# Slot logits: one folded matrix on chip and a bias in the exponential, in place of a rank-32 step for each batch

## The chip, the cores and the metric

The kernel runs on one core of a Trainium2 chip. Its time is the device time of one execution, in microseconds (us), as the median of several runs. Engines are called as in the profile: PE (TensorE), PEld (its weight loads), DVE (VectorE), ACT (ScalarE), POOL (GpSimd), SP (SyncE, which here only issues transfers).

## The reference, cut to what matters

A block with adaptive layer norm over x[16, 256, 128]: gated slot attention, and after it a mixture of 8 experts of which each token takes 2. In the attention, all in float32:

```python
h  = layernorm(x) * (1 + ca) + sa                       # [16, 256, 128]
q, k, v = rope(h @ Wq), rope(h @ Wk), h @ Wv            # 4 heads of 32
sk = clip(h @ sk_w1 @ sk_w2 + sk_b2, -32, 32)           # 128x16, 16x256, 256
sv = clip(h @ sv_w1 @ sv_w2 + sv_b2, -32, 32)           # 4 heads of 64 slots
wk, wv = exp(sk), exp(sv)
zk, zv = cumsum(wk, time), cumsum(wv, time)
S  = causal(q @ k.T);  p = softmax((S @ wk) * scale / zk)
A  = causal((p / zv) @ wv.T);  o = A @ v
x  = x + ga * ((rmsnorm(o) * gnorm_w * silu(h @ Wg)) @ Wo)
```

The change touches only how `exp(sk)` and `exp(sv)` come about.

## The kernel before, in words

Each engine has its own program, and they meet through counted semaphores (`need(engine, name, b)` waits until the producer of `name` has done batch b). The attention is a software pipeline over 16 batches of 256 tokens: `iteration(i)`, i from 0 to 20, holds on each engine a fixed, hand-ordered list of steps, each for the batch `b = i - lag`. The gap from one iteration to the next is about 16 to 17 us. When the pipeline ends, 71 tiles of 128 routed tokens go through the experts (lines 1592 to 1611 on PE, 731 on ACT), and then the two expert outputs of each token are combined.

The steps around the change, for the batch b = i - 3 in iteration i, with the names of the profile:

- ACT line 594 makes `hT` (128 features x 256 tokens) out of the transposed, normalised x in the PSUM bank b3.
- PE lines 1451 and 1452 make q, k and their rotated halves, into the banks b4 and b5. DVE lines 1087 and 1088 read them (`ropemul_rdy`).
- PE line 1495 multiplies `low1` (128 x 32: sk_w1 beside sv_w1) with `hT` into 32 partitions of b3; line 1496 makes the gate's logits with Wg.
- ACT line 687 copies that 32 x 256 block to `lT`. A row of ones in `lT` and a row of biases in `low2` make the bias part of the next product. `low2` (128 partitions, zero outside 33 rows) holds sk_w2 and sv_w2.
- PE line 1534, four matmuls (eight PE instructions in the trace) with `low2` and `lT`, makes the 4 x 128 slot logits of 256 tokens in b4 (sk) and b5 (sv).
- ACT lines 711 and 716 take the exponentials, 128 x 512 each, one instruction a bank, into `wkT` and `wvT`. DVE lines 889 clip them in the next iteration.

In ACT's list, line 687 is followed by two small instructions (692, 694), the copy of A (line 699, 128 x 1536, which waits for PE line 1375), g (705), its exponential (706), then 711, 716, and, as the first step of the next iteration, hT (594) of the next batch. In PE's list, line 1567 waits for that hT, since both use b3; all the rest of the next iteration's PE work stands behind it.

POOL masks S and A (line 397), adds up q and k (446, 455), normalises x (474) and issues the scatters of routed tokens (390), in a fixed order too. DVE chooses the experts in every second iteration, from i = 8 on (lines 906 to 922).

Ahead of the first batch, ACT's DMA queue loads small vectors into the rows of `vec_rows` (lines 574 and 575), `gnorm_w` last, then `wmod` (577). PE line 1388 transposes `vec_rows` when all of them have landed, DVE line 854 copies the result to `vecT`; from there come the modulation (lines 1391 to 1394), and only then the first x-norm and hT. `low1` and the other weights come through SP's queue.

Of the kernel before, what the change touches and what calls it, by code (L numbers as in the profile page):

```python
# [10 lines left out]
ACT = mybir.ActivationFunctionType  # L11
# [10 lines left out]
LOW = 16  # L22
# [24 lines left out]
def build(nc, inp, out):  # L47
# [7 lines left out]
    with ExitStack() as ctx:  # L55
        def sb(name, shape, dt=F32):
            return ctx.enter_context(nc.sbuf_tensor(name, shape, dt))
# [3 lines left out]
        def sem(name):  # L61
# [9 lines left out]
        low1 = sb("low1", [P, 2 * LOW])  # L71
        low2 = sb("low2", [P, 4, P])
        cosT, sinT = sb("cosT", [P, T]), sb("sinT", [P, T])
# [19 lines left out]
        R_LNW, R_LNB, R_RW, R_RB, R_GN, R_C, R_B1 = 0, 8, 16, 17, 18, 32, 48  # L93
        NROW = R_B1 + NE * NC
        GA, GB = 0, 1
# [44 lines left out]
        qT, kT = sb("qT", [P, 2, T]), sb("kT", [P, 2, T])  # L140
        lT = sb("lT", [P, 2, T])
        g_sb, eg = sb("g_sb", [P, 2, T]), sb("eg", [P, 2, T])
# [45 lines left out]

        names = """ld_x0 ld_x ld_qk ld_w ld_c ld_wmod ld_rows ld_ffn ld_b2 set_pool set_dve set_zero low2_ld ld_w1 vec_tp vec_rdy silu_e silu_rdy mod_mm mod_rdy mod_st modb_ld0 modb_ld1 modb_ld2 modb_ld3
            mv1_rdy ve1_rdy rstd1_rdy xn_rdy xT_tp hT_rdy qk_mm ropemul_rdy q_rdy k_rdy v_mm v_rdy glt_mm lT_rdy eg_rdy egc_rdy sigln_rdy sig_rdy gate_rdy  # L190
            skv_mm wkexp_rdy wexp_rdy wkclip_rdy clip_rdy wkT_tp wk_tok_rdy zk_rdy zv_rdy lnz_rdy r0_rdy rz_rdy
# [80 lines left out]
        def _(sp):  # L272
# [34 lines left out]
            sp.wait_ge(S["v_mm"], NB)  # L307
            sp.wait_ge(S["glt_mm"], NB)
            sp.dma_start(w1s[:, :, 0:FF], inp["w1"].rearrange("e p i -> p e i")).then_inc(S["ld_w1"], 16)
# [256 lines left out]
        def _(act):  # L566

            act.wait_ge(S["set_zero"], 1)
            rows = ((R_C, NB, "c"), (R_LNW, NE, "exp_ln_w"), (R_LNB, NE, "exp_ln_b"), (R_B1, NE * NC, "b1"), (R_RW, 1, "router_ln_w"), (R_RB, 1, "router_ln_b"))
            for r, n, name in rows:  # L570
                src = inp[name] if n > 1 else inp[name].unsqueeze(0)
                if name == "b1":
                    src = src.rearrange("e (c p) -> (e c) p", p=P)
                act.dma_start(vec_rows[r:r + n, :], src).then_inc(S["ld_c" if name == "c" else "ld_rows"], 16)
            act.dma_start(vec_rows[R_GN:R_GN + 1, :].rearrange("o (h c) -> o h c", h=H),
                          inp["gnorm_w"].unsqueeze(0).unsqueeze(1).broadcast_to([1, H, HD])).then_inc(S["ld_rows"], 16)
# [4 lines left out]
            nc.scalar.activation(cT[:, 1, :], cT[:, 0, :], ACT.Exp, scale=-1.0).then_inc(S["silu_e"], 1)  # L581
            for n, w2, bias in ((0, "sk_w2", "sk_b2"), (1, "sv_w2", "sv_b2")):
                act.dma_start(low2[n * LOW:(n + 1) * LOW, 2 * n:2 * n + 2, :],
                              inp[w2].rearrange("r (a c) -> r a c", a=2)).then_inc(S["low2_ld"], 16)
                act.dma_start(low2[2 * LOW:2 * LOW + 1, 2 * n:2 * n + 2, :],
                              inp[bias].unsqueeze(0).rearrange("o (a c) -> o a c", a=2)).then_inc(S["low2_ld"], 16)

            def iteration(i):
# [94 lines left out]
                if live(b):  # L683
                    if b == 0:
                        act.wait_ge(S["set_dve"], 1)
                    need(act, "glt_mm", b)
                    nc.scalar.copy(lT[0:2 * LOW, b % 2, :], b3[0:2 * LOW, T:2 * T]).then_inc(S["lT_rdy"], 1)  # L687

# [20 lines left out]
                if live(b):  # L709
                    need(act, "skv_mm", b)  # L710
                    nc.scalar.activation(wkT[:, b % 2, :, :], b4[:].rearrange("p (c n) -> p c n", c=2), ACT.Exp).then_inc(S["wkexp_rdy"], 1)

                b = i - 3
                if live(b):
                    need(act, "skv_mm", b)
                    nc.scalar.activation(wvT[:, b % 4, :, :], b5[:].rearrange("p (c n) -> p c n", c=2), ACT.Exp).then_inc(S["wexp_rdy"], 1)

# [112 lines left out]
        def _(dve):  # L830
            chain = [0]

            def link(ins):
                chain[0] += 1
                ins.then_inc(S["dve_chain"], 1)
                dve.wait_ge(S["dve_chain"], chain[0])
# [8 lines left out]
            nc.vector.memset(first[:], 0.0)  # L845
            nc.vector.memset(low2[:], 0.0).then_inc(S["set_zero"], 1)

            nc.vector.memset(ones[:], 1.0)
            nc.vector.memset(sq[:], 1.0)
            nc.vector.memset(eps_col, EPS)  # L850
            link(nc.vector.memset(lT[:], 0.0))
            nc.vector.memset(lT[2 * LOW:2 * LOW + 1, :, :], 1.0).then_inc(S["set_dve"], 1)
            dve.wait_ge(S["vec_tp"], 1)
# [494 lines left out]
        def _(pe):  # L1348
# [37 lines left out]
            pe.wait_ge(S["ld_c"], 16)  # L1386
            pe.wait_ge(S["ld_rows"], 16 * 6)
            tp(b3[:, 0:P], vec_rows[:], ident[:]).then_inc(S["vec_tp"], 1)
# [6 lines left out]
            pe.wait_ge(S["ld_qk"], 16 * N_QK)  # L1395
            pe.wait_ge(S["set_dve"], 1)
            pe.wait_ge(S["mod_rdy"], 1)
# [14 lines left out]
            def iteration(i):  # L1412
# [359 lines left out]
```

## Time and profile before

| | us |
|---|---|
| median of 3 runs | 486.29 |
| lowest, highest | 486.01, 487.35 |
| the profiled execution | 484.62 |
| its span, first to last instruction | 482.9 |
| busy: PE, DVE, POOL, ACT | 429.2, 389.8, 323.1, 314.8 |

How to read it. Busy times are sums over the whole span. A "wait" in a row of the timeline, in square brackets behind it, is the idle time of that engine just ahead of the instruction, and what ended it. In the chain of waits each piece starts when the one before it has released it; "issue" is time for which the profile shows no wait. Durations of neighbours on one engine overlap a little (a new instruction enters before the old one has drained), so the distance from one start to the next, called pitch here, is what an instruction costs in a full queue. The execution outside the span is 484.62 - 482.9 = 1.7 us.

### The profile page before, as it was taken

How to read it: one execution, taken by the hardware profiler on the slowest of the kernel's cores; microseconds unless marked ns; L12 is line 12 of the kernel's file. 1: busy time of each engine (PE TensorE's matmuls, PEld its weight loads, DVE VectorE, ACT ScalarE, POOL GpSimd, SP SyncE). 2: the span in 40 equal slices, each digit the busy share in tenths (PEclk: the TensorE clock that was granted, in tenths of full speed). 3: DMA queues.
4: the chain of work that ended last, by engine and by line, in shares of the span. 5: the costliest groups of instructions: out<-in, count | busy, mean ns of one | idle time of the engine just before them, and what ended most of it. 6: DMA issues, size and time to landing. Idle time of an engine off the chain costs nothing.

```text
span 482.9 us, 11604 instructions
## 1 busy us (share of the span) xinstructions
PE 429.2 (89%) x3330; PEld 362.7 (75%) x3330; DVE 389.8 (81%) x1111; ACT 314.8 (65%) x813; POOL 323.1 (67%) x388
## 2 busy tenths in 40 slices
PE   3589999999989899899899576799999999999990
PEld 1366777877767677677678455599999999999990
DVE  2679888999999999999999965468778678786485
ACT  1165869887877788688688635565555555555574
POOL 4675865599878878788786425277787556676532
PEclk9999999999999999999999957699999999999996
DMA  6960000000000000000000140126543222227244
GB/s 157 240 169 18 18 16 2 18 7 20 26 12 14 25 12 20 19 25 8 18 25 20 42 164 30 48 77 208 154 111 99 72 69 71 71 70 241 108 148 119
DMA packets 33933, 33.66 MB, mean 70 GB/s; under 512 B 7036, under 2 KB 27680, under 8 KB 33744
## 3 DMA queue, kind: packets, MB, share of 16 engines
q1 hardware_dynamic: 27600, 22.39, 16.8%
q0 software_dynamic: 4320, 9.22, 5.7%
q10 hardware_dynamic: 1952, 1.32, 1.0%
q8 instruction: 29, 0.48, 0.4%
q14 instruction: 32, 0.26, 0.2%
HBM read 20.43 MB, written 12.48 MB: 68 GB/s over the span
## 4 chain that ended last, share of the span: by engine, by line
PE 57%; DVE 29%; ACT 5%; issue 4%; POOL 3%; ACTq 0%; DMA 0%; DVEq 0%; POOLq 0%
PE sa_ps L1601 14%; PE sa_ps L1611 7%; PE bank L1611 6%; PE sa_ps L1375 5%; PE bank L1518 3%; PE bank L1592 2%; PE bank L1534 2%; DVE z L1044 2%; DVE z L1061 2%; PE bank L1451 2%; PE bank L1452 2%; DVE z L1125 2%; DVE rz L1135 2%; DVE wkT L889 1%; DVE mx L1165 1%
## 5 line engine op out<-in xcount | busy, mean ns | idle before, releaser
L731 ACT ACTIVATE work<-sa_ps,work 128x128 f32<-128x128 f32 x284 | 81.3, 369 | 59.0 <-PE sa_ps L1601 57.2
L484 POOL DMA_INDIRECT y_dram<-work,idxr x71 | 71.9, 1013 | 41.5 <-DVE idxr L1192 30.3
L390 POOL DMA_INDIRECT xe_dram<-xrow,slot x64 | 72.0, 1126 | 23.6 <-issue 14.1
L1601 PE MATMUL sa_ps<-work 128*128 128x128 f32 x568 | 78.5, 282 | 0.0
L1601 PEld LDWEIGHTS sa_ps<-work 128*128 128x128 f32 x568 | 69.7, 193 | 0.2 <-DVE work L1199 0.2
L1375 PE MATMUL sa_ps<-Px,wvT 64*128 64x128 f32 (+1 forms) x288 | 42.1, 341 | 5.6 <-DVE Px L1095 5.6
L1375 PEld LDWEIGHTS sa_ps<-Px,wvT 64*128 64x128 f32 x288 | 34.3, 195 | 15.3 <-DVE Px L1095 10.8
L397 POOL TENSOR_SCALAR_AFFINE_SELECT A_sb<-A_sb 128x768 f32<-128x768 f32 (+1 forms) x32 | 19.9, 647 | 30.6 <-ACT A_sb L699 30.4
L1611 PE MATMUL sa_ps<-w2s,work 128*128 x288 | 38.4, 276 | 0.6 <-DVE work L1225 0.6
L1611 PE MATMUL bank<-w2s,work 128*128 x280 | 37.1, 275 | 0.0
L1611 PEld LDWEIGHTS sa_ps<-w2s,work 128*128 128x128 f32 x288 | 35.4, 193 | 0.8 <-issue 0.8
L1611 PEld LDWEIGHTS bank<-w2s,work 128*128 128x128 f32 x280 | 34.1, 192 | 0.0
L1534 PE MATMUL bank<-lT,low 128*128 128x256 f32 x128 | 31.9, 392 | 0.6 <-ACT lT L687 0.6
L1199 DVE COPY work<-work 128x516 f32 x71 | 31.1, 439 | 0.1
L699 ACT COPY A_sb<-sa_ps 128x1536 f32<-128x1536 f32 x16 | 23.1, 1441 | 12.5 <-PE sa_ps L1375 12.5
L474 POOL TENSOR_SCALAR xn<-x_sb,mv,rs 128x128 f32<-128x128 f32 x32 | 30.9, 968 | 0.4 <-POOL rs L431 0.4
L1196 DVE TENSOR_SCALAR work<-bank,bt_sb 128x128 f32<-128x128 f32 x71 | 29.0, 408 | 2.5 <-issue 0.4
L397 POOL TENSOR_SCALAR_AFFINE_SELECT S_sb<-S_sb 128x768 f32<-128x768 f32 (+1 forms) x32 | 19.8, 641 | 15.8 <-ACT S_sb L634 15.8
L1368 PE MATMUL sa_ps<-qT,kT 32*128 32x128 f32 (+1 forms) x288 | 29.7, 327 | 0.2
L1368 PEld LDWEIGHTS sa_ps<-qT,kT 32*128 32x128 f32 x288 | 23.1, 184 | 6.6 <-issue 5.5
L1534 PEld LDWEIGHTS bank<-lT,low 128*128 128x128 f32 x128 | 23.0, 189 | 5.3 <-issue 0.9
L1061 DVE TENSOR_TENSOR_SCAN z<-ones,wvT 128x256 f32<-128x256 f32 x32 | 24.9, 818 | 1.6
(286 smaller groups left out, 1099.1 us busy)
## 6 DMA issues: line engine op xcount, KB each, us to landing
work<-xe_dram SPq DMA_DIRECT2D x71, 69.5 KB
work<-in_w SPq DMA_DIRECT2D x1, 2048.0 KB, 9.7
outf<-outf_dram SPq DMA_DIRECT2D x1, 2048.0 KB, 9.7
xrow<-y_dram SPq DMA_DIRECT2D x4, 512.0 KB, 5.8
out<-x_sb SPq DMA_DIRECT2D x7, 256.0 KB, 2.3
y_dram<-work,idxr POOLq DMA_INDIRECT x71, 2.7
modb<-mod_dram SPq DMA_DIRECT2D x16, 64.0 KB, 2.9
xe_dram<-xrow,slot POOLq DMA_INDIRECT x64, 2.5
```

What stands on the lines that cost most here:

```text
L390: nc.gpsimd.indirect_dma_start(xe_dram, bass.IndirectOffsetOnAxis(slot[:, 4 * batch + column:4 * batch + column + 1], 0), xrow[:, tile, :] ...
L397: last = nc.gpsimd.affine_select(out=blocks, in_=blocks, compare_op=ALU.is_ge, fill=0.0, base=0, pattern=[[0, n] for n in blocks.shape[1:- ...
L474: last = nc.gpsimd.tensor_scalar(xn[:, b % 2, tile, :], x_sb[:, 2 * b + tile, :], mv1[:, b % 4, tile, 0:1], rs1[:, b % 4, tile:tile + 1], ...
L484: nc.gpsimd.indirect_dma_start(y_dram, bass.IndirectOffsetOnAxis(idxr[:, n % RING["scat"]:n % RING["scat"] + 1], 0), y[:, n % RING["scat"] ...
L731: last = nc.scalar.activation(hid[:, n % 2, c, :], up_bank[n % 2][:, c * P:(c + 1) * P], ACT.Gelu, bias=w1c[:, n % 3, FF + c:FF + c + 1])
L1061: last = nc.vector.tensor_tensor_scan(z[:, b % 2, 2 + pair, :], ones[:], wvT[:, b % 4, pair, :], 0.0, ALU.mult, ALU.add)
L1199: nc.vector.tensor_copy(w1c[:, n % 3], w1s[:, bass.ds(e, 1), :].squeeze(1)).then_inc(S["w1c_rdy"], 1)
L1368: return mm(o, kT[d, b % 2, s * P:(s + 1) * P], qT[d, b % 2, t], start=True, stop=True)
L1375: return mm(o, wvT[m, b % 4, h // 2, s * P:(s + 1) * P], Px[m, b % 2, h // 2, t], start=True, stop=True)
L1534: last = mm((b4, b5)[n // 2][:, (n % 2) * T:(n % 2 + 1) * T], low2[:, n, :], lT[:, b % 2, :], start=True, stop=True)
L1601: last = mm(up_bank[n % 2][:, c * P:(c + 1) * P], w1c[:, n % 3, c * P:(c + 1) * P], xgT[:, n % 3, :], start=True, stop=True)
L1611: last = mm(down_bank[n % 2][:, 0:D], hid[:, n % 2, c, :], w2s[:, bass.ds(chosen[n], 1), c, :].squeeze(1), start=c == 0, stop=c == NC - 1)
```

## The change

`low1` is transposed on PE once, multiplied with `low2`, and the product `fold` (128 x 512) is kept. Line 1534 then multiplies `fold` with `hT` itself. The biases are loaded as four more rows of `vec_rows`, arrive in `vecT` with the others, and are given to the exponentials as a bias column. Each such column is one value for each partition, so each 128 x 512 exponential becomes two of 128 x 256.

```diff
-        lT = sb("lT", [P, 2, T])
+        fold1T, fold = sb("fold1T", [2 * LOW, P]), sb("fold", [P, 4, P])
@@ SP
-            sp.wait_ge(S["glt_mm"], NB)
+            sp.wait_ge(S["skv_mm"], NB)
@@ ACT, start
+            for r, name in ((R_LB, "sk_b2"), (R_LB + 2, "sv_b2")):
+                act.dma_start(vec_rows[r:r + 2, :], inp[name].rearrange("(a c) -> a c", a=2)).then_inc(S["ld_rows"], 16)
             act.dma_start(vec_rows[R_GN:R_GN + 1, :]...          # gnorm_w
...
-                act.dma_start(low2[2 * LOW:2 * LOW + 1, 2 * n:2 * n + 2, :],
-                              inp[bias].unsqueeze(0).rearrange("o (a c) -> o a c", a=2)).then_inc(S["low2_ld"], 16)
@@ ACT, iteration
                 if live(b):
                     if b == 0:
-                        act.wait_ge(S["set_dve"], 1)
-                    need(act, "glt_mm", b)
-                    nc.scalar.copy(lT[0:2 * LOW, b % 2, :], b3[0:2 * LOW, T:2 * T]).then_inc(S["lT_rdy"], 1)
+                        act.wait_ge(S["set_dve"], 2)
+                        act.wait_ge(S["fold_mm"], 1)
+                        nc.scalar.copy(fold1T[:], b6[0:2 * LOW, 0:P]).then_inc(S["fold_rdy"], 1)
+                        act.wait_ge(S["fold_mm"], 2)
+                        nc.scalar.copy(fold[:], b6[:].rearrange("p (n m) -> p n m", n=4)).then_inc(S["fold_rdy"], 1)
...
-                    nc.scalar.activation(wkT[:, b % 2, :, :], b4[:].rearrange("p (c n) -> p c n", c=2), ACT.Exp).then_inc(S["wkexp_rdy"], 1)
+                    for pair in range(2):
+                        last = nc.scalar.activation(wkT[:, b % 2, pair, :], b4[:, pair * T:(pair + 1) * T], ACT.Exp, bias=vecT[:, R_LB + pair:R_LB + pair + 1])
+                    last.then_inc(S["wkexp_rdy"], 1)
...                                                            # wvT the same, from b5
@@ DVE, start
-            link(nc.vector.memset(lT[:], 0.0))
-            nc.vector.memset(lT[2 * LOW:2 * LOW + 1, :, :], 1.0).then_inc(S["set_dve"], 1)
@@ PE, start
-            pe.wait_ge(S["ld_rows"], 16 * 6)
+            pe.wait_ge(S["ld_rows"], 16 * 8)
@@ PE, iteration, behind q and k (lines 1451, 1452)
+                    if b == 0:
+                        pe.wait_ge(S["ld_w"], 16 * N_W)
+                        tp(b6[0:2 * LOW, 0:P], low1[:], ident[:]).then_inc(S["fold_mm"], 1)
@@ PE, iteration, ahead of the gate's logits (line 1496)
-                    mm(b3[0:2 * LOW, T:2 * T], low1[:], hT[:, b % 2, :], start=True, stop=True)
+                    if b == 0:
+                        pe.wait_ge(S["low2_ld"], 32)
+                        pe.wait_ge(S["fold_rdy"], 1)
+                        mm(b6[:], fold1T[:], low2[:].rearrange("r n m -> r (n m)"), start=True, stop=True).then_inc(S["fold_mm"], 1)
@@ PE, iteration, the slot logits (line 1534)
-                        pe.wait_ge(S["low2_ld"], 64)
-                    need(pe, "lT_rdy", b)
+                        pe.wait_ge(S["fold_rdy"], 2)
                     need(pe, "ropemul_rdy", b)
                     for n in range(4):
-                        last = mm((b4, b5)[n // 2][:, (n % 2) * T:(n % 2 + 1) * T], low2[:, n, :], lT[:, b % 2, :], start=True, stop=True)
+                        last = mm((b4, b5)[n // 2][:, (n % 2) * T:(n % 2 + 1) * T], fold[:, n, :], hT[:, b % 2, :], start=True, stop=True)
```

## Rows read from the trace of the kernel before

**Rows 1.** The page: busy time of each engine, and the chain's shares by engine.

```profile
PE 429.2 (89%) x3330; PEld 362.7 (75%) x3330; DVE 389.8 (81%) x1111; ACT 314.8 (65%) x813; POOL 323.1 (67%) x388
...
PE 57%; DVE 29%; ACT 5%; issue 4%; POOL 3%; ACTq 0%; DMA 0%; DVEq 0%; POOLq 0%
```

**Rows 2.** The chain of waits, iteration 7: start, duration, what.

```profile
79.40 1.31 issue
...
83.10 0.41 PE bank L1567 x2
...
88.42 0.43 PE bank L1452 x2
...
90.18 0.55 PE bank L1495 x2
90.73 0.63 PE bank L1496 x2
```

**Rows 3.** ACT's timeline, iteration 7: start, duration, engine, line, work, [idle before].

```profile
78.33 0.34 ACT L687 COPY lT<-bank 32x256 f32<-32x256 f32 x1
78.58 0.29 ACT L692 ACTIVATE ln<-mv,eps_col 128x2 f32<-128x2 f32 x1
78.90 0.20 ACT L694 ACTIVATE rs<-ln 128x2 f32<-128x2 f32 x1
79.38 1.44 ACT L699 COPY A_sb<-sa_ps 128x1536 f32<-128x1536 f32 x1 [0.27 <-PE sa_ps L1375]
...
80.98 0.40 ACT L706 ACTIVATE eg<-bank 128x256 f32<-128x256 f32 x1
81.30 0.60 ACT L711 ACTIVATE wkT<-bank 128x512 f32<-128x512 f32 x1
81.80 0.59 ACT L716 ACTIVATE wvT<-bank 128x512 f32<-128x512 f32 x1
82.27 0.57 ACT L594 ACTIVATE hT<-bank,saT,caT 128x256 f32<-128x256 f32 x1
```

**Rows 4.** ACT's timeline, the copy of A in iteration 11.

```profile
145.65 1.44 ACT L699 COPY A_sb<-sa_ps 128x1536 f32<-128x1536 f32 x1 [0.65 <-PE sa_ps L1375]
```

**Rows 5.** The timelines of DVE and POOL at the masks, iterations 11 and 12.

```profile
148.01 0.69 DVE L1165 TENSOR_REDUCE mx<-bank 128x8 f32<-128x512 f32 x1 [0.59 <-PE bank L1542]
148.62 1.17 DVE L889 TENSOR_SCALAR wkT<-wkT 128x512 f32<-128x512 f32 x1
...
148.11 1.24 POOL L397 TENSOR_SCALAR_AFFINE_SELECT A_sb<-A_sb 128x768 f32<-128x768 f32 x2
...
155.72 1.24 POOL L397 TENSOR_SCALAR_AFFINE_SELECT S_sb<-S_sb 128x768 f32<-128x768 f32 x2 [0.65 <-ACT S_sb L634]
...
164.10 1.70 DVE L917 CAST xrow<-topi 128x8 f32<-128x8 uint32 x1
...
164.37 1.24 POOL L397 TENSOR_SCALAR_AFFINE_SELECT A_sb<-A_sb 128x768 f32<-128x768 f32 x2
```

**Rows 6.** The chain of waits in the start, up to the first batch's logits.

```profile
3.47 0.29 ACTq L574
...
4.10 2.06 DMA vec_rows<-in_gnorm_w
...
20.60 0.85 PE bank L1452 x2
21.45 0.56 PE bank L1495 x2
...
23.20 1.97 PE bank L1534 x8
```

**Rows 7.** Timeline of the start: the second batch's hT, and PE behind it.

```profile
26.17 0.57 ACT L594 ACTIVATE hT<-bank,saT,caT 128x256 f32<-128x256 f32 x1
...
27.18 0.66 PE L1443 MATMUL bank<-ident,wkT 128*128 128x128 f32 x4
```

**Rows 8.** A stage: busy time of PE, PEld, DVE, ACT, POOL (instructions), granted clock, DMA share, GB/s.

```profile
280.00:284.00 4.00, 3.36 (x16) 2.67 (x18) 3.90 (x9) 1.93 (x6) 0.96 (x1) 0.50 0.77 280
```

More of the change, by code:

```diff
@@ L71, in build @@
         low1 = sb("low1", [P, 2 * LOW])
-        low2 = sb("low2", [P, 4, P])
+        low2 = sb("low2", [2 * LOW, 4, P])
         cosT, sinT = sb("cosT", [P, T]), sb("sinT", [P, T])
@@ L93, in build @@
         R_LNW, R_LNB, R_RW, R_RB, R_GN, R_C, R_B1 = 0, 8, 16, 17, 18, 32, 48
-        NROW = R_B1 + NE * NC
+        R_LB = R_B1 + NE * NC
+        NROW = R_LB + 4
         GA, GB = 0, 1
@@ L187, in build @@
         nmr = sb("nmr", [P, 2, GROUP])
-        names = """ld_x0 ld_x ld_qk ld_w ld_c ld_wmod ld_rows ld_ffn ld_b2 set_pool set_dve set_zero low2_ld ld_w1 vec_tp vec_rdy silu_e silu_rdy mod_mm mod_rdy mod_st modb_ld0 modb_ld1 modb_ld2 modb_ld3
-            mv1_rdy ve1_rdy rstd1_rdy xn_rdy xT_tp hT_rdy qk_mm ropemul_rdy q_rdy k_rdy v_mm v_rdy glt_mm lT_rdy eg_rdy egc_rdy sigln_rdy sig_rdy gate_rdy
+        names = """ld_x0 ld_x ld_qk ld_w ld_c ld_wmod ld_rows ld_ffn ld_b2 set_pool set_dve low2_ld ld_w1 vec_tp vec_rdy silu_e silu_rdy mod_mm mod_rdy mod_st modb_ld0 modb_ld1 modb_ld2 modb_ld3
+            mv1_rdy ve1_rdy rstd1_rdy xn_rdy xT_tp hT_rdy qk_mm ropemul_rdy q_rdy k_rdy v_mm v_rdy glt_mm fold_mm fold_rdy eg_rdy egc_rdy sigln_rdy sig_rdy gate_rdy
             skv_mm wkexp_rdy wexp_rdy wkclip_rdy clip_rdy wkT_tp wk_tok_rdy zk_rdy zv_rdy lnz_rdy r0_rdy rz_rdy
@@ L566, in _ @@
         def _(act):
-            act.wait_ge(S["set_zero"], 1)
+            act.wait_ge(S["set_dve"], 1)
             rows = ((R_C, NB, "c"), (R_LNW, NE, "exp_ln_w"), (R_LNB, NE, "exp_ln_b"), (R_B1, NE * NC, "b1"), (R_RW, 1, "router_ln_w"), (R_RB, 1, "router_ln_b"))
@@ L581, in _ @@
             nc.scalar.activation(cT[:, 1, :], cT[:, 0, :], ACT.Exp, scale=-1.0).then_inc(S["silu_e"], 1)
-            for n, w2, bias in ((0, "sk_w2", "sk_b2"), (1, "sv_w2", "sv_b2")):
+            for n, w2 in ((0, "sk_w2"), (1, "sv_w2")):
                 act.dma_start(low2[n * LOW:(n + 1) * LOW, 2 * n:2 * n + 2, :],
                               inp[w2].rearrange("r (a c) -> r a c", a=2)).then_inc(S["low2_ld"], 16)
-                act.dma_start(low2[2 * LOW:2 * LOW + 1, 2 * n:2 * n + 2, :],
-                              inp[bias].unsqueeze(0).rearrange("o (a c) -> o a c", a=2)).then_inc(S["low2_ld"], 16)
             def iteration(i):
@@ L715, in iteration @@
                     need(act, "skv_mm", b)
-                    nc.scalar.activation(wvT[:, b % 4, :, :], b5[:].rearrange("p (c n) -> p c n", c=2), ACT.Exp).then_inc(S["wexp_rdy"], 1)
+                    for pair in range(2):
+                        last = nc.scalar.activation(wvT[:, b % 4, pair, :], b5[:, pair * T:(pair + 1) * T], ACT.Exp, bias=vecT[:, R_LB + 2 + pair:R_LB + 3 + pair])
+                    last.then_inc(S["wexp_rdy"], 1)
             act.wait_ge(S["set_route"], 2)
@@ L845, in _ @@
             nc.vector.memset(first[:], 0.0)
-            nc.vector.memset(low2[:], 0.0).then_inc(S["set_zero"], 1)
+            nc.vector.memset(low2[:], 0.0).then_inc(S["set_dve"], 1)
             nc.vector.memset(ones[:], 1.0)
             nc.vector.memset(sq[:], 1.0)
-            nc.vector.memset(eps_col, EPS)
-            link(nc.vector.memset(lT[:], 0.0))
-            nc.vector.memset(lT[2 * LOW:2 * LOW + 1, :, :], 1.0).then_inc(S["set_dve"], 1)
+            nc.vector.memset(eps_col, EPS).then_inc(S["set_dve"], 1)
             dve.wait_ge(S["vec_tp"], 1)
@@ L1395, in _ @@
             pe.wait_ge(S["ld_qk"], 16 * N_QK)
-            pe.wait_ge(S["set_dve"], 1)
+            pe.wait_ge(S["set_dve"], 2)
             pe.wait_ge(S["mod_rdy"], 1)
```

## The prediction

> **What bounds the kernel now.** I read the page first. PE is busy 429.2 of 482.9 us and holds 57% of the chain that ended last [rows 1]. Taken as an average this says that each PE instruction removed is time won: one matmul with `low1` less in each of 16 batches. So I went on to the chain in order of time, and counted where line 1495 stands on it: at 21.45 us (iteration 3), and in iterations 6, 7, 8, 9, 11, 13 and 15, seven times after the start; one of them is in [rows 2]. In the other nine batches PE waits later for something that `low1` doesn't move.
>
> Then I followed the loop in which those seven stand. In iteration 7 PE ends line 1375; ACT copies A (the "issue" piece of 1.31), then g, its exponential, the exponentials of sk and sv, and hT; only then may PE start line 1567 at 83.10, and all its work up to line 1495 (0.55), 1496 (0.63) and the next 1375 follows [rows 2, 3]. So the loop runs once through PE and once through the very ACT instructions that the change splits.
>
> From iteration 9 on the loop takes two iterations, and in the even one the chain names DVE. ACT's and POOL's timelines show what is behind it. POOL's mask of A stands at 164.37 and ends at 165.61; DVE's cast of 128x8, line 917, starts at 164.10 and lasts 1.70 us, until that mask is over; the clip at 148.62 lasts 1.17 us and ends 0.4 us behind the end of the mask at 149.35 [rows 5].  DVE thus runs up against POOL's mask in every one of these iterations, and POOL's row of work up to the mask begins with the mask of S, which waited 0.65 us for ACT's copy of S [rows 5], which again stands behind hT and line 1567.
>
> The Trainium skill has this as a rule: in "GPSIMD Engine Reference", section Key points, POOL shares its SBUF interfaces with DVE, and contends with DVE instructions in a two-port mode or with two SBUF inputs. The trace agrees (1.70 us for eight elements a partition). By that rule an earlier DVE gains nothing ahead of the mask; without it, the 0.59 us that DVE waits at 148.01 would be open to win.
>
> **The change part by part.** All sums are against the profiled execution, 484.62 us (span 482.9 and 1.7 around it), which lies 1.67 us below the median of 486.29; I add the same sum to the median.
>
> *PE, each batch.* Line 1495 goes: 0.55 us on the chain. Line 1496 behind it takes 0.63 where the same kind (128x128 weights, 256 columns, two instructions) takes 0.43 in line 1452 [rows 2]; the weight load after a 128x32 one seems not to be taken ahead. I expect that 0.20 to go too: 0.75 us, bounds 0.55 and 0.75. Line 1534 keeps its four matmuls and their size.
>
> *ACT, each batch, ahead of the copy of A.* Line 687 goes, pitch 78.58 - 78.33 = 0.25 us [rows 3]. The copy of A waited only 0.27 us for PE in iteration 7 [rows 3] (8, 10, 12, 14 and 16 are alike) and 0.65 in 11 [rows 4] (also 6, 9, 13, 15, where line 692 waits for DVE, so that the 0.25 doesn't help). With PE earlier by 0.75, the copy is earlier by 0.27 + 0.25 = 0.52 us in iterations 7 and 8, and by 0.65 in 6, 9, 11, 13 and 15. The rest of PE's gain is a new wait of PE at line 1567.
>
> *ACT, each batch, behind it.* Two exponentials of 128x512 with pitches 81.80 - 81.30 = 0.50 and 82.27 - 81.80 = 0.47, 0.97 together [rows 3], become four of 128x256. The pitch of such a one without bias is 81.30 - 80.98 = 0.32 [rows 3]. The bias column costs something: line 692, with one, takes 0.29, its neighbour 694, without, 0.20 [rows 3]; 0.08 to 0.09 each. So 4 x 0.40 = 1.60, which is 0.63 us more than 0.97. Bounds: the bias free, 4 x 0.32 - 0.97 = 0.31; the bias as dear as scale and bias of hT together, 0.57 against 0.40 [rows 3], 4 x 0.49 - 0.97 = 0.99. I take 0.63, since 692 and 694 are the pair that differs in the bias alone, as near as the trace has it.
>
> The Trainium skill, "ScalarE: Activation LUTs", section What ACT_TABLE_LOAD costs, gives an ACTIVATE 186 ns and 0.833 ns a column, about 93 ns more for each pointer operand, and an overlap of 93 ns. By it four cost 1.60 and the two old ones 1.04: 0.56 us more. It speaks against this change as the rows do; with 0.56 the sum below would be 0.5 us less.
>
> *Sum over the loops.* Iteration 6: -0.65 + 0.63 = -0.02. Iterations 7 and 8: 2 x (-0.52 + 0.63) = +0.22. Iterations 9, 11, 13, 15: 4 x (-0.65 + 0.63) = -0.08. Together +0.1 us. With 0.31 for the split it is -2.1, with 0.99 it is +2.6. In even iterations from 10 on the low1 matmul is off the loop (PE waited 1.1 us at line 1431 in iteration 12), and in 16 to 18 POOL's row of scatters leads, which isn't touched.
>
> *The start, vectors.* Two more transfers are issued ahead of `gnorm_w` on ACT's queue. Two such issues take 4.10 - 3.47 = 0.63 us [rows 6]. `gnorm_w` is the last to land and its landing is on the chain [rows 6]: with a little for the longer rows, +0.64 us, and all up to hT follows. Bounds 0.5 and 0.9. The two issues removed (line 585) stood in front of nothing urgent, as ACT next waits for the first transpose; the two memsets of `lT` had slack of over 2 us. `wmod` is issued 0.64 later too, but the vectors it meets are as late.
>
> *The start, fold.* Before: from 21.45 through lines 1495 and 1496 and ACT's line 687 PE comes to 1534 at 23.20 [rows 6]. After: the transpose, 0.55 less half the columns (0.22), 0.33, to 21.78; ACT's copy of 32x128, 0.25 and a hand-over, to 22.10; the matmul of 512 columns, twice 0.43 and some 0.1 to start, from 22.19 to 23.15; ACT's copy of 128x512, about the 0.60 of line 711 [rows 3], to 23.77; PE starts 1534 at 23.86. That is +0.66. Behind it come the four exponentials and hT of the next batch (before at 26.17 to 26.74), now to 27.99; PE's line 1443, which started at 27.18 [rows 7] and a little later by the chain, needs it, so that PE is 0.79 late. Bounds: 0.5 (the matmul hides something) and 1.7 (the new matmul runs at half clock, as line 1452 does until 21.45, 0.85 for 0.43 [rows 6, 2]). Nothing covers it: up to 44 us the chain goes on from ACT's line 645 through DVE, with no wait in it that could take up 1 us.
>
> *At no cost.* The wait of the `w1` load on skv_mm in place of glt_mm: the load also waits for the last S product, which comes later in PE's list. The wait for the weights in iteration 3: DVE's use of the same weights at 16.8 us shows that they have landed. Nothing new is queued behind either.
>
> Sum: 0.64 + 0.79 + 0.1 = 1.5 us slower: 486.1 for the profiled execution, 487.8 for the median. The kernel's measurement can't tell less than about 0.3%, 1.46 us, from no change, so the forecast stands on that border.
>
> **The rivals.**
>
> *A, PE's saving counts in full.* The seven places give 7 x 0.75 = 5.3 us, if ACT's split is hidden and line 1567 is released by something else than hT. For it: the chain does hold those places, and PE is 89% busy. Against: PE waited 0.3 us for hT at line 1567 in each such iteration already. It gives 486.29 - 5.3 + 1.4 = 482.4. It decides if PE isn't idle at line 1567 after the change.
>
> *B, DVE escapes the mask.* The removed wait of 0.59 in iterations 9, 11, 13, 15 lets the clip or the cast run ahead of POOL's mask, and 0.3 to 0.6 us of each is kept: 1.2 to 2.4 us, hence 485.4 to 486.6. Against: the cast was held although it began 0.27 us ahead of the mask's start.
>
> *C, the split at its upper bound, with the late start.* +2.6 and 0.9 + 1.7 make 491.5; half way there, 489.6, is already likelier.
>
> *D, the clock.* PE stands idle from 275.9 to 280.6 us, and behind that the granted clock is 0.50 (1.2 GHz), with PE busy for 3.36 of 4 us [rows 8]; at full clock that work would take half, 1.7 us less. If the fall or the rise comes one such stage earlier or later with the shifted times, 1.7 us are lost or won: 486.1 or 489.5. Nothing in the change says which.
>
> **How the numbers follow.** The forecast with its own range, 485.7 to 489.3 (the split from 0.4 to 0.85), has 0.62. A has 0.12, B 0.12, C 0.08, D the remaining 0.06. Faster by over 0.3% (below 484.8) holds A's 0.12, and 0.08 for B or D's good side together with a cheap split. Within 0.3% (to 487.75) holds a little under half of the forecast's case and most of B: 0.37. Slower: the rest of the forecast's case, C and half of D, 0.43. The range for 8 in 10 goes from 484.4 to 489.8; it leaves out A and the far end of C.
>
> **What would show it right or wrong.** Right: line 1388 about 0.6 us later; line 1534 of the first batch about 1.3 us later than 23.20; four exponentials with pitches near 0.40; line 699 waiting less than 0.27 in iteration 7's place; PE's idle time ahead of line 1567 grown from 0.3 to about 1 us; the time from one iteration to the next in iterations 6 to 8 still 15.8 to 16.0 us and two iterations later on still 33.8 to 34.0. Wrong: pairs of iterations under 33.3 us, the clip of wkT near 0.4 us in iterations 11 and 13, or pitches of the exponentials near 0.3.

## The result, and the profile after

The changed kernel takes 492.55 us (median of 4 runs, 490.88 to 495.51), the kernel before 486.50 on the same chip (486.01 to 487.35). The ratio is 1.0129, interval [1.0075, 1.0183]: slower by 6.1 us, where 1.5 was forecast and 489.8 was the end of the range. The direction was right, the size wrong. Slow runs (3 of 10 of e3, 1 of 10 of e10, 2 of 6 of e11 and, of the kernel before, one beside each group of variants) are left out of the ratios and intervals but not of the medians below, and the profiled execution of e3 is one of them.

The page of the kernel after: busy time by engine, and the shares of the chain that ended last.

```profile
PE 420.8 (86%) x3301; PEld 362.0 (74%) x3301; DVE 388.1 (79%) x1109; ACT 319.1 (65%) x831; POOL 324.1 (66%) x388
...
PE 57%; DVE 26%; ACT 7%; issue 5%; POOL 3%; DMA 1%; ACTq 1%; DVEq 0%; POOLq 0%
```

Against [rows 1] PE is busy 8.4 us less, and the span is 489.1 us where it was 482.9. So PE's work did go, and PE stood idle instead. The grouped lines of PE over the whole span (line, operation, count, then busy us, mean ns, then idle us ahead of it and what ended that) say where. Before:

```profile
L1375 PE MATMUL sa_ps<-Px,wvT 64*128 64x128 f32 (+1 forms) x288 | 42.1, 341 | 5.6 <-DVE Px L1095 5.6
L1567 PE MATMUL bank<-ident,xn 128*128 128x128 f32 x30 | 6.4, 298 | 3.9 <-ACT hT L594 3.8
```

After, the same two groups:

```profile
L1380 PE MATMUL sa_ps<-Px,wvT 64*128 64x128 f32 (+1 forms) x288 | 41.6, 339 | 13.2 <-DVE Px L1100 13.1
L1577 PE MATMUL bank<-ident,xn 128*128 128x128 f32 x30 | 6.2, 288 | 9.5 <-ACT hT L595 9.4
```

PE waits 7.6 us more for `Px`, the operand of its second group of reads, and 5.6 us more for hT. That is 13.2 us, against 16 x 0.75 = 12 us that I expected PE to lose in work. The forecast knew the second wait (line 1567). It did not see the first.

Where these waits for `Px` stand says more than their sum. In the kernel before there are two: 0.90 us at 44.45 (iteration 5) and 4.66 us at 280.64, and none in the iterations between them. In the kernel after PE waits for `Px` in every iteration from 5 to 18, from iteration 6 on 0.34 to 0.78 us each time, and 4.65 us behind them.

How the wait for `Px` comes about shows in the chain of waits of the kernel after, iteration 13 (start, duration, what):

```profile
178.18 0.43 PE bank L1456 x2
...
179.48 0.43 PE bank L1457 x2
...
180.93 0.41 DVE rot L1092
181.34 0.33 DVE rot L1093
181.67 0.33 DVE rot L1092
182.00 0.33 DVE rot L1093
182.33 0.61 DVE Px L1100
182.94 0.04 issue
182.99 1.57 PE sa_ps L1380 x11
```

The timelines of DVE and PE at the same place of the kernel before, and of PE in the kernel after:

```profile
174.78 0.68 DVE L1095 SCALAR_TENSOR_TENSOR Px<-bank,rz 128x512 f32<-128x512 f32 x1
175.52 1.57 PE L1375 MATMUL sa_ps<-Px,wvT 64*128 64x256 f32 x12
...
182.99 1.24 PE L1380 MATMUL sa_ps<-Px,wvT 64*128 64x256 f32 x9 [0.71 <-DVE Px L1100]
```

`Px` needs nothing that PE made lately, but in DVE's program it stands behind the four rotary products, and those need PE's q and k. `low1`'s matmul stood behind q and k on PE, beside these DVE instructions. Before, DVE's `Px` took from 174.78 to 175.46 and PE's reads began at 175.52, right behind line 1496, with no idle time noted. PE came to the reads just as `Px` was done. Two chains of equal length met there, and the change shortened one.

The time from one slot-logits group to the next (starts of line 1534, of 1544 and its like) tells what each stage pays. A "step" is the mean of iterations 6 to 8; a "pair" is 11 to 13 and 13 to 15.

```
kernel                     step    pairs          median us
before                     15.84   33.80  33.80   486.29
after                      16.00   34.27  34.28   492.55
split alone (e4)           16.33   34.27  34.25   489.45
low1 kept (e1)             16.32   34.26  34.26   488.75
whole exponentials (e3)    15.51   33.77  34.17   486.69
Px first (e10)             16.06   33.51  34.04   485.44
hT first (e9)              15.27   33.52  34.18   484.94
both first (e12)           15.33   *      34.04   482.72
and mended start (e11)     15.33   33.34  *      481.98
before, Px first (b10)     15.84   33.76  33.75   484.68
before, both first (b11)   15.55   *      33.45   483.83
```

The star is a pair with a stretch at half clock in it. Steps and pairs are of one execution each. The 492.55 of the second row stands beside 486.50, which is the first row with a fourth run; the others come from three chips: those of e1 and e3 stand beside 483.90 for the kernel before, e4, e9 and e10 beside 484.32, e11, e12, b10 and b11 beside 485.65. Compare ratios, not microseconds.

The start costs more than forecast as well. PE's timeline in the start of the kernel after:

```profile
21.47 1.06 PE L1457 MATMUL bank<-hT,Wkr 128*128 128x256 f32 x2
22.32 0.42 PE L1461 MATMUL bank<-ident,low 128*32 128x128 f32 x1
23.24 2.04 PE L1506 MATMUL bank<-low,fold1T 32*128 32x512 f32 x2 [0.49 <-ACT fold1T L688]
25.21 1.22 PE L1507 MATMUL bank<-hT,Wg 128*128 128x256 f32 x2
26.23 2.95 PE L1544 MATMUL bank<-hT,fold 128*128 128x256 f32 x8
```

The chain over the same time ends line 1457 at 22.53, where [rows 6] have 21.45: 1.08 us late with the vectors, not 0.64. What ends last there is no longer `gnorm_w`:

```profile
5.44 3.75 DMA wmod<-in_wmod
```

`wmod` is issued behind the two new transfers, and is the longer one. Then the speed of PE. The profile notes a granted clock of 1.00 throughout the start of both kernels, so it has to be read from the durations: a pair of instructions like that of line 1457 takes 1.06 us here and 0.59 later. Before, PE was at full speed by 21.45 (0.56 for line 1495 [rows 6]); here lines 1506 and 1507 and part of 1544 still run at half speed, and the product of the factors takes 2.04 us instead of some 0.96. PE's next stage (line 1448) begins at 31.39, where line 1443 began at 27.18 [rows 7]: 4.2 us late where I had 1.43.

Last, two stretches of the attention loops run at half clock, in which the kernel before has none. The windows of the kernel after (columns as in [rows 8]):

```profile
142.00:144.00 2.00, 2.00 (x9) 1.82 (x9) 1.97 (x4) 1.49 (x4) 1.73 (x3) 0.50 0.00 0
244.00:246.00 2.00, 2.00 (x10) 1.77 (x9) 2.00 (x4) 0.90 (x2) 1.42 (x2) 0.50 0.00 0
```

They reach from 141.0 to 144.4 and from 243.4 to 250.2. PE's last two waits ahead of the first are 0.79 and 1.06 us, ahead of the second 0.79 and 0.76; the kernel before, whose waits are 0.31 and 1.09 us at the place of the first and 0.31 and 0.91 at that of the second, stays at 1.00 there. The iterations that hold them are 2.0 and 2.9 us longer than their like in the kernel before. By iteration 18 the logits start at 274.14 instead of 263.13, 11.0 late: 4.2 from the start, some 2.7 from the loops and some 4.1 from these stretches (an estimate from the starts of the logits). Some 4.8 of it come back behind, where up to 320 us the kernel before runs some 27 us at half clock and this one 14. The span is 6.2 us longer in the end.

### The profile page after: what moved, and what is told of

Read it like the earlier page. It is cut to its first block, busy times and chain, and to the rows that moved or that the text cites. A ratio compares the mean times of both kernels' runs of the same rounds, so it can differ in the third digit from the quotient of the medians.

```text
span 489.1 us, 11548 instructions
## 1 busy us (share of the span) xinstructions
PE 420.8 (86%) x3301; PEld 362.0 (74%) x3301; DVE 388.1 (79%) x1109; ACT 319.1 (65%) x831; POOL 324.1 (66%) x388
## 4 chain that ended last, share of the span: by engine, by line
PE 57%; DVE 26%; ACT 7%; issue 5%; POOL 3%; DMA 1%; ACTq 1%; DVEq 0%; POOLq 0%
PE sa_ps L1611 13%; PE sa_ps L1621 7%; PE bank L1621 6%; PE sa_ps L1380 6%; PE bank L1529 3%; PE bank L1456 2%; PE bank L1457 2%; PE bank L1602 2%; DVE rot L1093 2%; DVE Px L1100 2%; PE bank L1544 2%; PE sa_ps L1373 2%; PE bank L1586 2%; DVE rot L1092 2%; DVE z L1130 1%
## 5 line engine op out<-in xcount | busy, mean ns | idle before, releaser
L1611 PE MATMUL sa_ps<-work 128*128 128x128 f32 x568 | 77.4, 279 | 0.0
L1380 PE MATMUL sa_ps<-Px,wvT 64*128 64x128 f32 (+1 forms) x288 | 41.6, 339 | 13.2 <-DVE Px L1100 13.1
L1544 PE MATMUL bank<-hT,fold 128*128 128x256 f32 x128 | 32.9, 401 | 0.0
L1544 PEld LDWEIGHTS bank<-hT,fold 128*128 128x128 f32 x128 | 23.9, 196 | 4.9 <-ACT fold L690 0.2
L1529 PE MATMUL bank<-S_sb,wk_tok 128*64 128x256 f32 (+1 forms) x256 | 25.6, 345 | 0.0
```

The lines of the kernel that those rows point to most:

```text
L1380: return mm(o, wvT[m, b % 4, h // 2, s * P:(s + 1) * P], Px[m, b % 2, h // 2, t], start=True, stop=True)
L1529: last = mm(b7[half * M:(half + 1) * M, pair * T + ch * P:(pair + 1) * T], wk_tok[:, b % 2, ch, h * M:(h + 1) * M], causal_part(S_sb, h, c ...
L1611: last = mm(up_bank[n % 2][:, c * P:(c + 1) * P], w1c[:, n % 3, c * P:(c + 1) * P], xgT[:, n % 3, :], start=True, stop=True)
```

## The experiments

The theories were: **S**, the split exponentials alone make the loss; **P**, PE's saving is lost because `Px` is late on DVE; **G**, the half-clock stretches, brought on by PE's new waits, are a cost of their own.

**c1_after** is the changed kernel again, on the chip of e1, e2 and e3.

> The changed kernel once more, on the chip of the three others of this call. Theory G (clock): it is about 6 us slower than before, and somewhere between 35 and 270 us its trace shows the granted clock at 0.50 for 3 to 8 us behind an idle time of PE, though not at the same place each time. Rival S (the split exponential alone): the same time every run, without such stretches in this trace.

Measured: 490.33, ratio 1.0137 [1.0052, 1.0222]; starts of the logits within 0.33 us of those of the first execution up to 132 us. Ahead of 275 us there is one half-clock stretch (242.9 to 246.3) instead of two: the place and number of them belong to the execution, the 16.00 and 34.3 to the kernel.

**e1_keep_low1** puts the removed matmul back; its result is unused.

```diff
+                    mm(b3[0:2 * LOW, T:2 * T], low1[:], hT[:, b % 2, :], start=True, stop=True)
                     mm(b3[:, 0:T], Wg[:], hT[:, b % 2, :], start=True, stop=True).then_inc(S["glt_mm"], 1)
```

> The changed kernel with the low1 matmul of each batch (line 1495 of before) put back; its result is read by nobody. PE has the work of before again, ACT the split of after. Theory G: no stretch at half clock in iterations 4 to 18; each of the seven loops that hold low1 is now longer by the split, about 0.5 us, so the last slot logits start at 263.1 + 4.2 (start) + 3.6 = about 271 us against 274.1 in the changed kernel, and the kernel is 1 to 4 us faster than it although PE does more. Rival S: the matmul returns 0.55 to 0.75 us to each of seven loops, so the kernel is 3 to 5 us slower than the changed one, 495 to 498 us.

Measured: 488.75, 1.0133 [1.0033, 1.0233]; step 16.32, pair 34.26. Removing the matmul is worth 0.32 us a step in iterations 6 to 8, and nothing (34.27 against 34.26) in the pairs. Its waits:

```profile
L1380 PE MATMUL sa_ps<-Px,wvT 64*128 64x128 f32 (+1 forms) x288 | 41.4, 338 | 5.6 <-DVE Px L1100 5.5
L1578 PE MATMUL bank<-ident,xn 128*128 128x128 f32 x30 | 6.2, 289 | 9.4 <-ACT hT L595 9.3
```

With the matmul back the wait for `Px` is at 5.6 again, that of the kernel before, and none of it stands in the loops (0.91 us at 46.27, 4.64 at 286.85). So in the pairs the matmul and the wait for `Px` are the same time, spent in one way or the other. A half-clock stretch stayed (240.5 to 243.9), although PE had its work back: G predicted none. The medians decide nothing here: 488.75 is 1.6 us under that of c1_after, inside the 1 to 4 that G named but not clear of noise, and S as it was written down (495 to 498) missed.

**e2_filler** has three dummy matmuls of 128x128 ahead of PE's wait for hT.

```diff
                     need(pe, "xn2_rdy", b)
+                    for _ in range(3):
+                        mm(b7[:, T + P:2 * T], ident[:], ident[:], start=True, stop=True)
                     need(pe, "eg_rdy", b + 3)
```

> The changed kernel with three dummy matmuls of 128x128 in each iteration (ident times ident, into unused columns of a free bank) in front of PE's wait for hT (line 1577), where PE is idle for 0.79 us; they take about 0.66 us. Theory G: no half clock in iterations 4 to 18, the last slot logits start at about 269 us, 4 to 6 us faster than the changed kernel, near 487. Rival S: the idle time is only filled, the same as the changed kernel within 1 us; where PE has no idle time there, slower by up to 2 us.

Measured: 491.27, 1.0165 [1.0076, 1.0254]. The wait for hT is gone from PE (0.0 for its line 1579), and there still are half-clock stretches at 50.8 to 54.2 and 142.9 to 146.4. G's remedy missed; S's number, the same as the changed kernel within 1 us, came out (0.9 above c1_after).

**e3_whole** has the two exponentials whole again; the biases are left out.

```diff
-                    for pair in range(2):
-                        last = nc.scalar.activation(wkT[:, b % 2, pair, :], b4[:, pair * T:(pair + 1) * T], ACT.Exp, bias=...)
-                    last.then_inc(S["wkexp_rdy"], 1)
+                    nc.scalar.activation(wkT[:, b % 2, :, :], b4[:].rearrange("p (c n) -> p c n", c=2), ACT.Exp).then_inc(S["wkexp_rdy"], 1)
...                                     # wvT the same
```

> The changed kernel with one 128x512 exponential a bank as before, and without the biases sk_b2 and sv_b2 (left out). It takes the split away and keeps the fold. Both theories: each of seven loops 0.5 us shorter, 3.6 us. Theory G: PE also waits less for hT (0.3 instead of 0.8 us), so no or fewer stretches at half clock: 485 to 488 us. Rival S: 3.6 us only, 489 us, with stretches as before.

Measured: 486.69, 1.0036 [0.9987, 1.0086]; step 15.51, pairs 33.77 and 34.17. The split is worth 0.49 us in each step. Without it the change does win 0.33 us a step over the kernel before, and nothing in the pairs (33.80); the wait for `Px` is as in the changed kernel:

```profile
L1376 PE MATMUL sa_ps<-Px,wvT 64*128 64x128 f32 (+1 forms) x288 | 42.0, 341 | 13.9 <-DVE Px L1096 13.8
L1573 PE MATMUL bank<-ident,xn 128*128 128x128 f32 x30 | 6.2, 290 | 3.6 <-ACT hT L595 3.5
```

**e4_split_before** is the reverse: the kernel before, with its exponentials split and given a bias column (`eps_col`).

> The kernel before with each 128x512 exponential in two of 128x256, each with a bias column (eps, 1e-5, in place of none, so the slot weights are 1e-5 off). Only the split, with low1, lT and the old start. Line 687 stays too. If the loops lose just the split: 0.5 us in each of the seven loops that go through ACT, early iterations 16.3 in place of 15.84, two later ones 34.3 in place of 33.8, 3 to 4 us slower than before. If the split is hidden when the start isn't late: within 1 us of before.

Measured: 489.45, 1.0112 [1.0038, 1.0186]; step 16.33, pairs 34.27 and 34.25, no half clock ahead of 274 us.

```profile
L1379 PE MATMUL sa_ps<-Px,wvT 64*128 64x128 f32 (+1 forms) x288 | 41.8, 340 | 4.9 <-DVE Px L1099 4.8
L1571 PE MATMUL bank<-ident,xn 128*128 128x128 f32 x30 | 6.2, 288 | 9.6 <-ACT hT L594 9.5
```

The whole wait for hT is the split's, and by the ratio nearly all of the loss is there with nothing else of the change in the kernel (1.0112 against 1.0129, neither surer than some 0.5 to 0.7%). S holds for the size of the loss; P says why the removed work doesn't pay for it.

**e7_both** mends the start: the bias rows go to SP's queue, `low1` is loaded and transposed first, and the product is made ahead of the first hT.

```diff
@@ SP, ahead of Wq's load
+            for r, name in ((R_LB, "sk_b2"), (R_LB + 2, "sv_b2")):
+                sp.dma_start(vec_rows[r:r + 2, :], inp[name].rearrange("(a c) -> a c", a=2)).then_inc(S["ld_rows"], 16)
+            sp.dma_start(low1[:, 0:LOW], inp["sk_w1"]).then_inc(S["low2_ld"], 16)
+            sp.dma_start(low1[:, LOW:2 * LOW], inp["sv_w1"]).then_inc(S["low2_ld"], 16)
@@ PE, behind the modulation's matmuls
+            tp(b6[0:2 * LOW, 0:P], low1[:], ident[:]).then_inc(S["fold_mm"], 1)
+            pe.wait_ge(S["fold_rdy"], 1)
+            mm(b6[:], fold1T[:], low2[:].rearrange("r n m -> r (n m)"), start=True, stop=True).then_inc(S["fold_mm"], 1)
```

> The changed kernel with its start mended: the two bias transfers go through SP's queue, idle then, low1 is loaded ahead of Wq, and the fold is made behind the modulation matmuls, while PE waits for the first x-norm. Theory: of the 3.9 to 4.2 us by which the changed kernel's fifth iteration is late all go, and PE starts q and k with more work behind it, so its clock may rise earlier: the fifth batch's loop stands at 46 to 48 us (before 48.3), and the kernel is 4 to 6 us faster than the changed one, 1 us either way of before. If the fold's place doesn't matter (a clock that rises late anyway), only 1 us is won.

Measured: 490.65, 1.0139 [1.0074, 1.0205]. The first logits start at 23.77 and the second batch's at 33.69, 0.6 and 0.2 us behind the kernel before, but the third's at 51.13 instead of 48.26, in a stretch at half clock (47.6 to 54.4). The chain of waits of this kernel also names the SP queue, where four more transfers stand ahead of its other work:

```profile
19.86 10.94 SPq L299
...
31.30 4.57 DMA mod_tmp<-in_out_ln_b
```

That costs next to nothing, however: the transfer has landed at 35.87, and DVE's product ahead of its reader runs until 35.79.

So the mended start won nothing that a median shows.

**e10_px_first** is the test of P: the changed kernel, with DVE's `Px` moved ahead of the rotary products, and nothing else.

```diff
@@ DVE, iteration, ahead of the rotary products instead of behind them
+                b = i - 5
+                if live(b):
+                    need(dve, "pT_tp", b)
+                    need(dve, "rz_rdy", b)
+                    nc.vector.scalar_tensor_tensor(out=Px[:, b % 2, :, :], in0=b6[:]..., scalar=-1.0,
+                                                   in1=rz[:, b % 2, 2:4, :], op0=ALU.mult, op1=ALU.mult).then_inc(S["px_rdy"], 1)
```

> The changed kernel with one DVE step moved: Px (line 1100) ahead of the four multiplications with cos and sin, so that it no longer stands between the ranks and PE's line 1380. Theory P (what line 1495 gave back was lost to a wait for Px): line 1380 no longer waits for Px (0.71 us in iteration 13 of the changed kernel), and two undisturbed iterations together take 33.7 us or less in place of 34.3; early ones 15.9 or less in place of 16.0; about 2 to 3 us in all. Rival (POOL's mask and the split set the pair, as the prediction had it): 34.3 stays.

Measured: 485.44, 1.0017 [0.9972, 1.0062]. The loss is gone, and of the waits for `Px` only that of 4.66 us behind the loops is left.

```profile
L1380 PE MATMUL sa_ps<-Px,wvT 64*128 64x128 f32 (+1 forms) x288 | 41.7, 340 | 4.8 <-DVE Px L1089 4.7
L1577 PE MATMUL bank<-ident,xn 128*128 128x128 f32 x30 | 6.2, 288 | 8.4 <-ACT hT L595 8.3
```

**b10_before_px** is its control: the same move in the kernel before.

> The kernel before with one change: VectorE's product Px of a batch (s_tp6 times rz) stands ahead of the rotary products instead of behind them. Control for theory P, which says that the PE time of the removed low1 matmul was lost because Px, which PE's reads wait for, hung on VectorE's order and not on PE's. In the kernel before, PE came to the reads just as Px ended (0.0 us of wait there), so P expects little here: pairs of iterations 33.80 us now, 33.4 to 33.8 with the new order, the median 0 to 3 us under before (481.5 to 484.5). The rival (moving Px is worth 5 us in any kernel, and has nothing to do with the change) expects pairs under 33.2 and 479 to 480.

Measured: 484.68, 0.9998 [0.9967, 1.0030], step and pairs unchanged to 0.05 us. The same edit is worth 1.2% in the changed kernel and nothing in the kernel before. That shows P as far as it says that the change made `Px` late for PE, and that time is lost by it: without the change, PE itself came no sooner than `Px`. It doesn't show that all 1.2% are this wait. The edit was expected to win 2 to 3 us, and between the logits of iterations 5 and 18 the traces have 214.5 us with it and 221.7 without, of which some 4.1 are the two half-clock stretches. That leaves some 3 us for `Px` (an estimate).

The step in iterations 6 to 8 didn't shorten with it, however (16.06 against 16.00): there the loop through hT holds, and the pairs won 0.8 and 0.2 us. The profiled execution of e10 also has no half clock ahead of 270 us, and its start is that of an execution in which PE came to full speed in time:

```profile
21.07 0.82 PE L1457 MATMUL bank<-hT,Wkr 128*128 128x256 f32 x2
...
22.49 1.09 PE L1506 MATMUL bank<-low,fold1T 32*128 32x512 f32 x2 [0.49 <-ACT fold1T L688]
...
24.26 1.99 PE L1544 MATMUL bank<-hT,fold 128*128 128x256 f32 x8
```

The same instructions as in the changed kernel's start, with full speed from within line 1457 on (0.82 us instead of 1.06): the logits start at 24.26, 1.06 us behind the kernel before, and not 3.0.

**e9_ht_first** is e7 with ACT's hT for the next batch moved between the exponentials of wkT and those of wvT.

> The kernel with the mended start, and on ACT hT of the next batch between the exponentials of sk and of sv, so that PE's line 1577 waits for one split exponential less (pitch 0.73). The loop through ACT gets 0.5 to 0.7 us shorter, where PE itself or Px doesn't follow at once: early iterations 15.4 to 15.6, pairs 33.6 to 34.0; 2 to 4 us faster than with the mended start alone. Rival: Px or POOL's mask takes it all, 16.0 and 34.3 stay.

Measured: 484.94, 1.0023 [0.9988, 1.0057], where e7 has 1.0139; step 15.27. PE's wait for hT falls to 0.8 us, the wait for `Px` is still 13.2. So the loss goes with this wait as well, and with the split (e3), though in both PE waits for `Px` as long as in the changed kernel. Two things make it together: the split lengthens the loop, and the wait for `Px` keeps PE's saving from paying for it. Mending one of them is enough. Whether the order of e9 alone, without the mended start, would do it was not run.

**e12_px_ht, b11_before_px_ht and e11_all** put both moves into the changed kernel, into the kernel before, and into the one with the mended start.

> The change with hT of the next batch between the two pairs of exponentials and Px ahead of the rotary products, its start left as the change has it. The same loops as the full set (pairs 33.0 to 33.4, early 15.2), and a start up to 2 to 4 us later than with the mended start: 481 to 486. If it is as fast as the full set, the mended start was worth nothing (its own SyncE queue is late there).

> The kernel before with Px ahead of the rotary products on VectorE, and ScalarE's hT of the next batch ahead of the exponential of wvT (instead of behind both). PE waits 0.30 us for hT each batch in the kernel before; with the swap the wait goes, and 0.3 us per iteration of 16 are saved at most: pairs 33.1 to 33.5, median 478 to 482 where the before runs read 484.3. If ScalarE is what sets the pace of the pairs, nothing changes (484).

> The change with everything that the runs so far pointed to: bias rows loaded by SyncE's queue, low1's transpose first, the folded product made ahead of the first hT (mended start), hT of the next batch between the two pairs of exponentials, and Px ahead of the rotary products. Theory P and the hT theory together: early iterations 15.2 us as with the hT order alone, pairs 33.0 to 33.4 (33.8 before; 34.3 in the changed kernel), start no more than 1 us behind before's: 479 to 483, under the kernel before by 1 to 5 us. If the removed PE work is worth nothing even with both waits gone, it ends with b11, no faster.

Measured: e12 482.72, 0.9996 [0.9956, 1.0036]; b11 483.83, 0.9983 [0.9954, 1.0013]; e11 481.98, 0.9888 [0.9835, 0.9941]. The interval of e11 rests on four runs; its median over all six is 0.992 of the median before (485.65). It is the only version with an interval below 1, and by so few runs not proven better than b11. The median of e12 reads 2.9 us less than that of the kernel before, yet its ratio is 0.9996: the runs of e12 go from 481.3 to 487.8 and those of the kernel before from 481.3 to 489.5, and a median in so wide a spread moves by itself. What PE waits for in e12:

```profile
L1380 PE MATMUL sa_ps<-Px,wvT 64*128 64x128 f32 (+1 forms) x288 | 41.4, 338 | 4.0 <-DVE Px L1089 3.9
L1577 PE MATMUL bank<-ident,xn 128*128 128x128 f32 x30 | 6.3, 290 | 0.3
L1586 PE MATMUL bank<-A_sb,v_tok 128*32 128x256 f32 (+1 forms) x256 | 14.4, 344 | 9.5 <-POOL A_sb L398 9.5
```

And in b11, with `low1`'s matmul in it:

```profile
L1375 PE MATMUL sa_ps<-Px,wvT 64*128 64x128 f32 (+1 forms) x288 | 41.4, 338 | 3.9 <-DVE Px L1084 3.9
L1567 PE MATMUL bank<-ident,xn 128*128 128x128 f32 x30 | 6.2, 290 | 0.1
L1576 PE MATMUL bank<-A_sb,v_tok 128*32 128x256 f32 (+1 forms) x256 | 14.4, 344 | 6.2 <-POOL A_sb L397 6.2
```

Both old waits are gone (what is left for `Px` is the one behind the loops), and POOL's mask of A is what PE waits for: 9.5 us with the change, 6.2 without. The undisturbed pair is 33.34 in e11 (11 to 13) and 33.45 in b11 (13 to 15), as expected. The 34.04 of e12, which was to be 33.0 to 33.4, is the pair 13 to 15 too; its pairs 10 to 12 and 14 to 16 have 33.34. The 0.7 us more stand in the iteration from 13 to 14, which takes 16.58 us in e12, 16.59 in e11 and 16.60 in e10, against 15.53 in b11. Just ahead of it DVE's product of z and POOL's sum for q run beside each other, and both are long; an iteration later they aren't. In e12 the chain of waits goes on from that sum through POOL's row to the mask of A. That this makes the 0.7 is read from the timelines and was not tried. The timelines of e12:

```profile
177.46 1.75 DVE L1130 TENSOR_TENSOR z<-z,r 128x1024 f32<-128x1024 f32 x1
...
193.95 1.20 DVE L1130 TENSOR_TENSOR z<-z,r 128x1024 f32<-128x1024 f32 x1
...
178.05 1.73 POOL L456 TENSOR_TENSOR qT<-rot 128x256 f32<-128x256 f32 x1
...
194.78 0.96 POOL L456 TENSOR_TENSOR qT<-rot 128x256 f32<-128x256 f32 x1
```

Of PE's saving 0.2 us a step is left (15.33 against 15.55), and between e12 and b11, which differ in the change alone, the whole kernel shows none. With the waits out of the way the change as it stands is worth nothing that can be measured; with the mended start (e11) that is open. POOL holds 10% of the chain that ended last in e12 and 9% in e11, but 1% in b11, where PE holds 68%: what PE saved meets POOL's row of work. That POOL sets the pace in every iteration isn't shown; over the whole span it was idle for 21.2 us ahead of its masks of A in e12, waiting for ACT's copy of A. The chain's shares in e12 and in b11:

```profile
PE 54%; DVE 24%; POOL 10%; ACT 6%; issue 4%; DMA 1%; ACTq 1%; DVEq 0%; POOLq 0%
PE 68%; DVE 23%; ACT 4%; issue 2%; POOL 1%; DMA 0%; ACTq 0%; DVEq 0%; POOLq 0%
```

## Why the prediction was wrong

**The step that failed** is "with PE earlier by 0.75, the copy is earlier by 0.27 + 0.25 = 0.52 us in iterations 7 and 8, and by 0.65 in 6, 9, 11, 13 and 15". The copy of A waits for PE nearly as long as before. ACT's timeline of the kernel after, the copies of iterations 6 and 11, and of 7:

```profile
67.72 1.44 ACT L702 COPY A_sb<-sa_ps 128x1536 f32<-128x1536 f32 x1 [0.66 <-PE sa_ps L1380]
...
152.63 1.44 ACT L702 COPY A_sb<-sa_ps 128x1536 f32<-128x1536 f32 x1 [0.62 <-PE sa_ps L1380]
...
83.72 1.44 ACT L702 COPY A_sb<-sa_ps 128x1536 f32<-128x1536 f32 x1 [0.20 <-PE sa_ps L1380]
```

I wanted 0.65 of [rows 4] to go to zero; 0.62 is left. Between line 1496 and the copy stand the reads, and I never looked at what releases those. The chain named PE there only because `Px` ended a few hundredths of a microsecond ahead of it. That gain was to pay for the split. In the single iterations the forecast still came close: it had +0.11 us for 7 and for 8, and the step grew by 0.16. It failed where the loop takes two iterations: -0.02 us was forecast for a pair, and +0.47 came. The sum over the loops was to be +0.1; by the starts of the logits it is 2 x 0.16 + 0.49 (from 8 to 9) + 4 x 0.47, about 2.7 us (an estimate). One slip beside it changes no term: with iteration 3, line 1495 stands on the chain for eight of the 16 batches, so eight others are left, not nine.

**The split** was sized well. The same stretch as in [rows 3], from the first exponential to hT, in the kernel after:

```profile
154.56 0.84 ACT L715 ACTIVATE wkT<-bank,vecT 128x256 f32<-128x256 f32 x2
155.29 0.84 ACT L722 ACTIVATE wvT<-bank,vecT 128x256 f32<-128x256 f32 x2
156.00 0.58 ACT L595 ACTIVATE hT<-bank,saT,caT 128x256 f32<-128x256 f32 x1
```

156.00 - 154.56 = 1.44 where there were 0.97: +0.47, for my 0.63 (bounds 0.31 to 0.99). The steps of e3 and e4 give 0.49. The estimate of 0.56 worked out from the Trainium skill, "ScalarE: Activation LUTs", section What ACT_TABLE_LOAD costs, is nearer to the 0.47 than mine.

**The start** was right in its mechanism and off in two terms: the vectors cost 1.08 instead of 0.64, as `wmod` became the last to land (I had written that the vectors it meets are as late; it is later than they are), and PE at half speed through the product and beyond costs up to 3 us where my upper bound had 1.7. At full speed, as in e10, the logits start 1.06 late, where I said 1.3.

**Rival A** (PE's saving in full) had PE not idle at line 1567 as its condition: it is idle 9.5 us. **Rival B** (DVE escapes the mask) fails too; DVE's cast in the kernel after is held as before:

```profile
135.62 1.70 DVE L922 CAST xrow<-topi 128x8 f32<-128x8 uint32 x1
```

**Rival C** has the number (491.5), with half of its mechanism: the start was late as it says, the split was not at its bound. **Rival D** (the clock) I had at 1.7 us, and single stretches cost 2.0 and 2.9 in the profiled execution. But it can explain little of the median. On one chip the mean granted clock was 0.966 over 5 runs of the changed kernel (c1_after) and 0.969 over the 12 runs of the kernel before that count: some 3 us more at half clock, worth at most 1.5 us (an estimate). And at the same clock, 0.966 to 0.968, the kernel before took 482.3 to 487.1 us and the changed one 488.9 and 490.9. What sets off these stretches in one execution and not in the next is open. No run settles it; e1 and e2 show that giving PE work in place of its waits doesn't end them, and b11, the kernel before with both moves, has one too (168.6 to 172). The start by itself was not tried alone in the kernel before either, so its share of the median, between 1 and 4 us, is from traces only.

## What to carry to other kernels

When work is taken from the engine that the chain names, look behind it at the next instruction that has an operand from another engine, and read when that operand was ready: a producer that ended just ahead of it leaves the chain's row without a wait, and can take the whole gain. If the producer is late only by its place in its own program, moving it is part of the change. And where a saving is to pay for a cost elsewhere in the same loop, forecast the cost without the saving as a case of its own: in the pairs that is what happened here.

## What the runs showed of the hardware that was not expected

By the durations of its rows, the same instruction stream comes to full speed between 21 and 22 us in one execution and only behind 26 us in another: the product of the factors took 1.09 us in e10 and 2.04 in the changed kernel, with PE's rows ahead of it alike but for 0.4 us of lateness. The profile's granted clock doesn't show this: it is 1.00 in both starts. Later it does show the half clock: 0.50 stood in windows in which PE was busy for 2.00 of 2.00 us, behind two waits of 0.8 to 1.1 us, in the middle of a loop whose other iterations, with waits much alike, ran at 1.00. And a DVE product of 128x1024 took 1.75 us instead of 1.20, and a POOL sum of 128x256 1.73 instead of 0.96, where the two ran beside each other.
